# Twenty of 42 weighted columns of a graph convolution added by TensorE in PSUM instead of by VectorE

**Trace summary.** How to read it: one execution, slowest core, us unless ns; L and a number is a source line. 1 busy time by engine, 2 the same in 40 slices (tenths; PEclk the granted TensorE clock), 3 DMA queues, 4 the chain that set the end, 5 groups by cost and what they waited for, 6 DMA issues and landing times. The chain is left out here.

```text
span 7362.1 us, 112987 instructions
## 1 busy us (share of the span) xinstructions
PE 2842.5 (39%) x28649; PEld 2355.1 (32%) x28650; DVE 4586.0 (62%) x10704; ACT 1481.4 (20%) x3863; POOL 3673.1 (50%) x4402
## 2 busy tenths in 40 slices
PE   4269933466777323443234423445300000002244
PEld 3258713355666322442233422344200000000122
DVE  9767536677888456775567846677545555554334
ACT  0123201112222212222122222344311111110000
POOL 0055414555444245553455535544467776664666
PEclk9999997677888666676667766666655555555677
DMA  1024314445455233344333443334322222222345
GB/s 23 10 74 107 96 33 125 126 122 137 121 122 127 67 72 77 87 81 70 72 78 87 82 68 70 77 76 74 53 52 56 56 59 55 57 56 64 77 95 94
DMA packets 293996, 576.70 MB, mean 78 GB/s; under 512 B 137262, under 2 KB 182043, under 8 KB 273827
## 3 DMA queue, kind: packets, MB, share of 16 engines
q0 software_dynamic: 113232, 255.82, 21.7%
q1 hardware_dynamic: 142642, 278.18, 12.3%
q10 hardware_dynamic: 38049, 41.86, 1.8%
HBM read 479.10 MB, written 29.32 MB: 69 GB/s over the span
## 5 line engine op out<-in xcount | busy, mean ns | idle before, releaser
L3053 PE MATMUL bank<-tab,oh 128*128 128x136 bf16 x11700 | 920.5, 253 | 651.1 <-PEq L3045 557.6
L3053 PEld LDWEIGHTS bank<-tab,oh 128*128 128x128 bf16 x11700 | 891.0, 114 | 711.2 <-issue 711.2
L1422 PE MATMUL bank<-ident,hid 128*128 128x128 f32 x125 | 55.8, 447 | 2480.9 <-PEq L1421 2464.5
L1422 PEld LDWEIGHTS bank<-ident,hid 128*128 128x128 f32 x125 | 22.7, 182 | 2527.5 <-issue 2527.5
L2791 POOL DMA_INDIRECT land_a<-table,idx_a x624 | 654.0, 1048 | 228.4 <-issue 166.1
L2810 POOL DMA_INDIRECT land_r<-table,idx_r x492 | 503.9, 1024 | 214.6 <-issue 117.5
L2976 ACT ACTIVATE rows<-bank 128x408 f32<-128x408 f32 x936 | 399.1, 515 | 771.4 <-ACTq L2975 769.1
L2901 DVE TENSOR_TENSOR prod<-prod 128x128 f32<-128x128 f32 (+4 forms) x621 | 537.0, 865 | 14.6
L2887 DVE TENSOR_TENSOR prod<-rows,bank 128x5376 f32<-128x5376 f32 x75 | 431.6, 5755 | 52.4 <-DVEq L2886 52.4
L3312 PE MATMUL bank<-tab_l,oh_l 128*128 128x384 bf16 x1250 | 263.3, 381 | 382.2 <-PEq L3306 351.2
L2602 PE MATMUL bank<-tab_l,oh_l 128*128 128x128 bf16 x3846 | 356.9, 232 | 122.5 <-PEq L2565 120.4
(11 more groups left out here) (512 smaller groups left out, 8246.9 us busy)
## 6 DMA issues: line engine op xcount, KB each, us to landing
loc<-el_loc SPq DMA_DIRECT2D x78, 1088.0 KB, 5.7
loc_l<-el_loc SPq DMA_DIRECT2D x52, 1088.0 KB, 6.6
typ_l<-el_typ SPq DMA_DIRECT2D x52, 672.0 KB
rows_r<-land_r SPq DMA_DIRECT2D x123, 272.0 KB
landings_l<-landings_l SPq DMA_DIRECT2D x41, 784.0 KB
attr<-in_edge_attr ACTq DMA_DIRECT2D x75, 343.8 KB
land_a<-table,idx_a POOLq DMA_INDIRECT x936, 2.5
land_r<-table,idx_r POOLq DMA_INDIRECT x492, 3.7
```

The source lines that it names most:

```text
L3053: last = pe.matmul(got[g % full][:, (c - of[0]) * W1:(c - of[0] + 1) * W1], oh[:, o], tab[:, t, x], start=n == 0, stop=n == len(parts) - 1 ...
```

**Starting point.**

- time, median of 3: 7352.52 us
- profiled execution: its own time / span: 7363.79 us / 7362.1 us
- busy over the span: PE, DVE, ACT, POOL: 39%, 62%, 20%, 50%
- the three convolutions: about 2520 to 5280 us
- in 2500 to 5300 us: 75 products of 42 columns: 431.6 us, 5755 ns each
- same stretch: 198 scalings of one column by a weight in PSUM (L2891): 55.1 us, 278 ns each
- same stretch: VectorE's wait ahead of the overflow turns (L2874, 123 times): 344.6 us
- one block with one overflow turn (4016.96 to 4044.95 us): 27.99 us

**Task.**

```python
h = (x @ W).reshape(n, H, D)                 # H = 8 heads of 16
e = leaky_relu(e_src[src] + e_dst[dst], 0.2)
w = jnp.exp(e - m[dst])                      # m: maximum per node
out = segment_sum(h[src] * alpha[:, :, None], dst, num_segments=n)   # alpha = w / (sum of w)
```

**Patch.** VectorE makes the products in three instructions (columns 0 to 9, 10 to 19, 20 to 41). TensorE multiplies the first twenty, two columns (256 elements) at a time, by the float32 identity and accumulates ten such matmuls in one PSUM bank; it does so between the second and the third of the twelve bank groups of the next run's gather. VectorE's tree adds the other 22, and two more additions bring in the two halves of the bank. The gather has five banks instead of six. Overflow turns are as before.

```diff
+SUMMED = 20
+SUMROW = 2
...
-            got = ps_got if makes_features else ps_got + bank[2:5]
+            got = ps_got + bank[2:4]
+            ps_sums = bank[4][:, 0:SUMROW * D]
...
+                        for c0, c1 in zip((0,) + summed, summed):
+                            products(c0, c1).then_inc(s("products_ready"), 1)
+                        products(own_sums, n).then_inc(s("rows_used"), 1)
...
+                        left = prod[:, own_sums:n]
+                        n -= own_sums
                         while n > 1:
                             half = n // 2
-                            dve.tensor_tensor(prod[:, 0:half], prod[:, 0:half], prod[:, half:2 * half], ALU.add).then_inc(ch.semaphore, ch.one())
+                            dve.tensor_tensor(left[:, 0:half], left[:, 0:half], left[:, half:2 * half], ALU.add).then_inc(ch.semaphore, ch.one())
...
+                        if summed:
+                            dve.wait_ge(s("products_summed"), 1)
+                            dve.sem_inc(s("products_summed"), -1)
+                            for k in range(SUMROW):
+                                dve.tensor_tensor(sum_c[:], ps_sums[:, k * D:(k + 1) * D], sum_c[:], ALU.add).then_inc(ch.semaphore, ch.one())
+                                dve.wait_ge(ch.semaphore, ch.count)
...
-                            turns = weigh(b, rows[:], 0, MC, "rows_free", onehots, lambda: turns_of_overflow(dve, r))
+                            turns = weigh(b, rows[:], 0, MC, "rows_free", onehots, lambda: turns_of_overflow(dve, r), summed=(SUMMED // 2, SUMMED))
...
+                    def add_products():
+                        n = SUMMED // SUMROW
+                        for k in range(n):
+                            if k % (n // 2) == 0:
+                                pe.wait_ge(s("products_ready"), 1)
+                                pe.sem_inc(s("products_ready"), -1)
+                            last = pe.matmul(ps_sums, ident[:], prod[:, k * SUMROW:(k + 1) * SUMROW].rearrange("p c d -> p (c d)"),
+                                             start=k == 0, stop=k == n - 1)
+                        last.then_inc(s("products_summed"), 1)
...
                         for g, of in enumerate(columns):
+                            if g == 2 and not of_pass:
+                                add_products()
                             pe.wait_ge(s(f"bank_free{g % full}"), 1)
```

More of the change, by code:

```diff
@@ L2869, in split_table, with weigh @@
                         dve.sem_inc(ch.semaphore, -ch.clear())
-                    def weigh(b, of, first, n, free, meanwhile=None, behind=None):
+                    def weigh(b, of, first, n, free, meanwhile=None, behind=None, summed=()):
                         now = sc[:, first:first + n]
+                        own_sums = summed[-1] if summed else 0
                         dve.tensor_tensor(now, of[:, :, D:W1], slots(blk(own1, b, W1, D + REC), n), ALU.add).then_inc(ch.semaphore, ch.one())
@@ L2886, in weigh, with products @@
                         dve.sem_inc(s("exped"), -1)
-                        dve.tensor_tensor(prod[:, 0:n].rearrange("p s (h d) -> p s h d", h=HEADS),
-                                          of[:, :, 0:D].rearrange("p s (h d) -> p s h d", h=HEADS),
-                                          wt[:, first:first + n].unsqueeze(3).broadcast_to([P, n, HEADS, HD]), ALU.mult).then_inc(s("rows_used"), 1)
+                        def products(c0, c1):
+                            return dve.tensor_tensor(prod[:, c0:c1].rearrange("p s (h d) -> p s h d", h=HEADS),
+                                                     of[:, c0:c1, 0:D].rearrange("p s (h d) -> p s h d", h=HEADS),
+                                                     wt[:, first + c0:first + c1].unsqueeze(3).broadcast_to([P, c1 - c0, HEADS, HD]), ALU.mult)
+                        for c0, c1 in zip((0,) + summed, summed):
+                            products(c0, c1).then_inc(s("products_ready"), 1)
+                        products(own_sums, n).then_inc(s("rows_used"), 1)
                         dve.tensor_reduce(sum_w[:], wt[:, first:first + n].rearrange("p s h -> p h s"), AX.X, ALU.add).then_inc(ch.semaphore, ch.one())
@@ L2898, in weigh @@
                         dve.tensor_tensor(den[:], den[:], sum_w[:], ALU.add).then_inc(ch.semaphore, ch.one())
+                        left = prod[:, own_sums:n]
+                        n -= own_sums
                         while n > 1:
                             half = n // 2
-                            dve.tensor_tensor(prod[:, 0:half], prod[:, 0:half], prod[:, half:2 * half], ALU.add).then_inc(ch.semaphore, ch.one())
+                            dve.tensor_tensor(left[:, 0:half], left[:, 0:half], left[:, half:2 * half], ALU.add).then_inc(ch.semaphore, ch.one())
                             if n % 2:
-                                dve.tensor_tensor(sum_c[:], sum_c[:], prod[:, n - 1], ALU.add).then_inc(ch.semaphore, ch.one())
+                                dve.tensor_tensor(sum_c[:], sum_c[:], left[:, n - 1], ALU.add).then_inc(ch.semaphore, ch.one())
                             dve.wait_ge(ch.semaphore, ch.count)
                             n = half
-                        dve.tensor_tensor(sum_c[:], sum_c[:], prod[:, 0], ALU.add).then_inc(ch.semaphore, ch.one())
+                        dve.tensor_tensor(sum_c[:], sum_c[:], left[:, 0], ALU.add).then_inc(ch.semaphore, ch.one())
                         dve.wait_ge(ch.semaphore, ch.count)
+                        if summed:
[4 more added lines that the diff above has]
+                                dve.wait_ge(ch.semaphore, ch.count)
                         dve.sem_inc(ch.semaphore, -ch.clear())
```

**Outcome.** New time over old: 1.0155, so slower.

| | before | after |
|---|---|---|
| time, median | 7353.5 us (8 runs, 7349.31 to 7355.86) | 7467.73 us (8 runs, 7462.26 to 7471.92) |
| ratio after to before | | 1.0155, 95% interval 1.0144 to 1.0166 |
| span of the profiled execution | 7362.1 us | 7459.1 us |
| PE busy | 2842.5 us | 3180.5 us |
| DVE busy | 4586.0 us | 4426.0 us |

The kernel is 1.55% slower, by 114 us in the medians and 97 us in the two profiled executions. VectorE does 160 us less work, TensorE 338 us more.

What follows compares the result with a forecast made beforehand. VectorE's tree and TensorE's gather were taken to end almost together, the gather delaying VectorE through ScalarE's exponential. Losses of 107 and 12 us on 7352.5 gave about 7470 us; predicted 7465 us, range 7395 to 7570.

Steps and rivals of the forecast that it cites:

- VectorE and TensorE end almost together, so VectorE's saving turns into waiting: One-overflow-step blocks, 28.0 us each: VectorE's tree and TensorE's gather end almost together; VectorE's gain of about 1.8 us becomes waiting.
- It is the place of the exponential in ScalarE's queue that passes the delay on: Overflow step: ScalarE reaches VectorE's exponential only after copying all next rows, still being gathered; 2.0 us of delay remains.
- The new matmuls hold TensorE for 5.5 us: After 18 of 150 gather matmuls: ten float32 matmuls, 0.85 us each at half clock, 0.43 at full, about 5.5 us.
- ScalarE's 0.82 us of idle time is slack, so a gather 2.8 us late delays VectorE by 2.0 us: Before the overflow exponential: ScalarE ready 2.8 us later, its slack 0.82 us, leaving 2.0 us of delay.
- The remaining 132 gathers take 0.061 us each: TensorE's gather after the new matmuls: 132 at 0.061 us, ending about 4040.0 instead of 4037.2.
- 17 blocks a pass lose 2.1 us, the others 0.5 each: Of 25 blocks a pass, 17 one-overflow-step blocks lose 107 us over three passes; others, awaiting GpSimd's gathers, 12 us together.
- The other side: Full-clock, overlapping matmuls hold TensorE at most 2 us; VectorE gains 1.8 us on 51 to 75 blocks; faster: chance 0.09.

**Why the prediction was right in its time, and where its terms missed.**

The main cause: in a block with one overflow turn, VectorE needs an exponential from ScalarE, ScalarE makes it only after copying the next run's rows, and TensorE must gather those first. The change puts ten float32 matmuls, 6.2 us a run, in front of most of that gather. The gather ended 3.47 us later in the block that was compared, ScalarE could take up only 0.40 us of that, and the block grew from 28.0 to 30.7 us. Forty-four such blocks, the two at a pass's end among them, lost 110 us together; the thirty blocks with several turns gave 14 back, which makes the 97 us between the profiled executions. With two of the ten matmuls the kernel took 7334.09 us instead of 7467.73, faster than before (7355.91).

**VectorE and TensorE end almost together, so VectorE's saving turns into waiting.** It held. VectorE came 1.90 us earlier to the overflow turn (1.8 forecast) and waited 5.60 us instead of 0.63. With TensorE's matmuls kept and all 42 columns added by VectorE, one-turn blocks of the first two passes took 30.6 to 30.7 us, the same as with the change.

**It is the place of the exponential in ScalarE's queue that passes the delay on.** It held. With that one exponential moved ahead of the last copies of rows, the kernel took 7377.72 us, 90 us less, although TensorE did all its new work.

**The new matmuls hold TensorE for 5.5 us.** This term was too small: 6.28 us in the block compared. The forecast took 0.85 us for each at the half clock and 0.43 at the full one, and the clock's rise some 4.2 us after TensorE began, as before. The prices were about right, the moment was not. The stretches of the same block after the change (length, busy times, granted clock, DMA share, GB/s):

```profile
4068.00:4069.50 1.50, 1.50 (x6) 1.23 (x5) 1.50 (x2) 0.00 (x0) 1.20 (x2) 0.50 0.48 55
4069.50:4070.50 1.00, 1.00 (x4) 0.82 (x3) 1.00 (x1) 0.00 (x0) 0.69 (x2) 0.50 0.68 57
4070.50:4071.50 1.00, 1.00 (x4) 0.73 (x4) 1.00 (x1) 0.00 (x0) 0.51 (x2) 0.50 1.03 57
4071.50:4073.00 1.50, 1.50 (x8) 1.32 (x7) 1.47 (x6) 0.79 (x2) 0.52 (x2) 1.00 0.77 35
```

The clock is at 0.50 until 4071.5, 5.5 us after TensorE began at 4065.97, so 1.4 us more than forecast passed at half speed. That is worth about 0.7 us and explains most of the 0.8. The forecast took the moment from one block, and that was a weak basis: over the 28 one-turn blocks of the first two passes before the change, the rise came anywhere from 2.7 to 6.0 us after TensorE's start, while the gather ended at 12.61 us in every one. After the change it came 5.3 to 5.7 us after the start in 22 of the 28. The Trainium skill (FP8 and Floating Point Precision, TensorE Precision Notes) says that true float32 takes four passes through the array. The trace agrees: a 128-column one took 447 ns at the half clock, 1.2 GHz, where four passes of 128 columns come to 427 ns as an estimate.

**ScalarE's 0.82 us of idle time is slack, so a gather 2.8 us late delays VectorE by 2.0 us.** This term was misread. Of the 0.82 us, 0.42 remains ahead of the exponential even when VectorE has long been ready (in all 28 such blocks after the change), so 0.40 us was to spare. The gather ended 3.4 us later on average in the first two passes, not 2.8, and 3.4 less 0.4 makes 3.0. In the third pass there was almost no slack to begin with: VectorE already waited 1.9 us for this exponential on average (0.63 in the first two passes), the gather ended 14.2 us after the products before the change and 16.2 after it, and the blocks lost those 2.0 us.

**The remaining 132 gathers take 0.061 us each.** They took 7.97 us, 0.060 each. The Trainium skill (TensorE: Matmul & The Clock Gate, Wait — 56ns, not 53.3ns?) gives columns / 2.4 GHz + 2.5 ns from start to start at the full clock, an estimate of 59 ns for 136 columns, which the trace bears out.

**17 blocks a pass lose 2.1 us, the others 0.5 each.** The sum was close, its factors were not. Fifteen blocks a pass have one turn. They lose 2.9, 2.6 and 2.0 us in the three passes; in the first two that is more than forecast, because the matmuls hold TensorE longer and the slack is smaller. The other ten do not lose 0.5 us, they gain 0.46: over the thirty of them VectorE's wait for the first overflow exponential grows by 115 us, but its wait for the later overflow rows, which GpSimd gathers, shrinks by 73 us, so much of TensorE's delay is absorbed, and VectorE's saving outweighs the rest (with VectorE adding all 42 columns these thirty blocks lost 1.8 us together instead of gaining 13.9). The sum came to 97 to 114 us where 119 was forecast because these errors have opposite signs; the forecast of 7465 us owes part of its closeness to that, and that part is luck.

**The other side, matmuls that hold TensorE for at most 2 us and a time near 7240 us.** With two matmuls, which took 1.97 us in the block looked at, the kernel came to 7334.09 us. So its condition was not met by the change, and its price was also too high by 94 us: ScalarE and TensorE end too close behind VectorE for the 1.8 us a block to come through.

**What to carry to other kernels.**

Before work is moved from the busiest engine to an idler one, follow what that one does next in its own queue: here TensorE, 39% busy, was 0.4 us from holding up VectorE through ScalarE's queue in the one-turn blocks of two passes, and held it up already in the third. Idle time ahead of an instruction is not all slack; part of it can stay even where the data have long been ready, as 0.42 of the 0.82 us did here. An operation that a busy engine waits for should stand in its producer's queue ahead of work that serves a later step; moving one exponential was worth 90 of 114 us in the changed kernel, which was then still 22 us slower than the kernel before; moving it there was not tried. And after such a wait is gone, work out the next chain (here GpSimd's gathers) before counting on the whole saving.

**What the runs showed of the hardware that was not expected.**

The moment at which TensorE's clock rises moves against the work: in the 28 one-turn blocks of the first two passes it came 2.7 to 6.0 us after TensorE started in the kernel before, and 3.2 to 5.7 us in the kernel after, where most blocks settled at 5.6. The same ten matmuls took 6.28 us in the block compared and 5.07 us in a block of the kernel with the earlier exponential, where the clock had risen during the first half of them. With six banks and no float32 matmuls the moment made no difference to the gather's end, 12.61 us after the products in all 28, as an early rise only made the pause for a free bank longer (0.57 to 2.14 us).

A short pause can cost more than itself. With five banks instead of six and nothing else changed, TensorE paused 1.75 us in one block and 2.00 us in the next; after the second the granted clock fell from 1.00 to 0.50 for over 3 us and the block took 29.5 us instead of 27.8. Eight of the 28 one-turn blocks of the first two passes went that way, which cost about 13 us of the 38 by which that kernel was slower. The length of the pause alone does not decide it: in the eight it was 1.94 to 2.17 us and in the other twenty 1.51 to 1.90, but with six banks pauses of up to 2.14 us left the clock at 1.00. In the eight the clock had risen 0.6 to 0.9 us before the pause, in the blocks with six banks and a pause of over 1.9 us 1.7 to 1.9 us before it. What decides it was not tried.
